# Order of the first patch tiles, split constants, stacked embedding rows and an earlier value unit in a ViT block on one core

**Trace summary.** The page is one execution under the profiler, slowest core; times in us unless marked ns, Lnnn a source line. Parts: engine busy times, 40 slices in busy tenths (PEclk is TensorE's granted clock), DMA queues, the critical chain, the costliest instruction groups (busy, mean ns, idle before and its releaser), DMA issues.

```text
span 188.2 us, 4236 instructions
## 1 busy us (share of the span) xinstructions
PE 181.1 (96%) x1569; PEld 163.7 (87%) x1569; DVE 115.3 (61%) x278; ACT 111.0 (59%) x382; POOL 83.5 (44%) x79
## 2 busy tenths in 40 slices
PE   7899999999999999998899999999999999999991
PEld 2588887899988888987799999999899999999991
DVE  0745664600266777788847778887457556655653
ACT  3155885166487766668859342675947665865700
POOL 1038859498023333335541034223315758394600
PEclk9999999999999999999999999999999999999997
DMA  5999917756500000029210048899019899321324
GB/s 180 361 408 414 354 26 212 165 138 260 186 5 0 0 3 0 5 51 386 81 73 26 0 158 290 288 388 349 2 22 347 253 340 373 75 28 17 72 78 129
DMA packets 18203, 30.79 MB, mean 164 GB/s; under 512 B 1630, under 2 KB 13621, under 8 KB 18091
## 3 DMA queue, kind: packets, MB, share of 16 engines
q1 hardware_dynamic: 16848, 28.77, 45.3%
q0 software_dynamic: 672, 0.59, 2.4%
q10 hardware_dynamic: 664, 1.18, 1.8%
HBM read 26.31 MB, written 1.80 MB: 149 GB/s over the span
## 4 chain that ended last, share of the span: by engine, by line
PE 79%; ACT 8%; DVE 5%; DMA 4%; issue 1%; DVEq 0%; SPq 0%; ACTq 0%
PE bank L1327 15%; PE bank L1343 12%; PE bank L1061 12%; PE bank L1163 8%; ACT e_sb L536 7%; PE bank L1035 7%; PE bank L1206 4%; DMA patches_sb<-patches 4%; PE bank L1143 3%; PE bank L1126 2%; DVE neg_max L742 2%; PE bank L1018 2%; PE bank L984 2%; PE bank L1114 1%; PE bank L1354 1%; PE bank L990 1%
## 5 line engine op out<-in xcount | busy, mean ns | idle before, releaser
L536 ACT ACTIVATE e_sb<-bank,neg_max 111x111 f32<-111x111 f32 (+1 forms) x96 | 31.7, 354 | 13.3 <-DVE neg_max L742 13.3
L392 POOL TENSOR_TENSOR e_sb<-e_sb,row_inv 111x444 f32<-111x444 f32 (+1 forms) x24 | 20.1, 845 | 35.9 <-DVE row_inv L761 35.9
L1327 PE MATMUL bank<-xe_sb,w 128*128 128x93 f32 x256 | 29.8, 275 | 0.2 <-issue 0.2
L1327 PEld LDWEIGHTS bank<-xe_sb,w 128*128 128x128 f32 x256 | 29.2, 192 | 0.5 <-issue 0.4
L424 POOL TENSOR_TENSOR w_lo<-w,w_hi 128x1024 fp32r<-128x1024 f32 x8 | 21.3, 2666 | 9.3 <-ACT w_hi L599 5.9
L599 ACT ACTIVATE w_hi<-w 128x1024 fp32r<-128x1024 f32 x16 | 16.0, 1050 | 9.7 <-PE bank L1343 9.7
L1061 PE MATMUL bank<-lnT_hi,w_hi 128*128 128x296 f32 x64 | 20.7, 324 | 0.2 <-DVE kT_sb L775 0.2
L536 ACT ACTIVATION_READ_ACCUMULATOR e_sb<-bank,neg_max 111x1 f32 (+1 forms) x96 | 20.8, 217 | 0.0
L640 ACT ACTIVATE bank<-bank,b_sb 128x93 f32<-128x93 f32 x64 | 15.8, 313 | 6.0 <-PE bank L1327 6.0
L1061 PE MATMUL bank<-lnT_hi,wqk_lo 128*128 128x296 f32 x64 | 19.2, 299 | 0.0
L1061 PE MATMUL bank<-lnT_lo,w_hi 128*128 128x296 f32 x64 | 19.0, 298 | 0.0
(11 more groups left out here) (161 smaller groups left out, 455.1 us busy)
## 6 DMA issues: line engine op xcount, KB each, us to landing
w<-w SPq DMA_DIRECT2D x16, 1024.0 KB, 7.4
patches_sb<-patches SPq DMA_DIRECT2D x4, 384.0 KB, 8.0
w_raw<-wv SPq DMA_DIRECT2D x1, 1024.0 KB, 10.8
w_raw<-wq SPq DMA_DIRECT2D x1, 1024.0 KB, 13.5
w_raw<-wk SPq DMA_DIRECT2D x1, 1024.0 KB, 16.2
wo_sb<-wo SPq DMA_DIRECT2D x1, 1024.0 KB, 18.5
wT_sb<-wT ACTq DMA_DIRECT2D x2, 384.0 KB, 5.2
b_sb<-b SPq DMA_DIRECT2D x1, 744.0 KB
```

Of the source, the lines that this page charges most:

```text
L392: pool.tensor_tensor(e, e, row_inv[0:n, g % 2, b, :].unsqueeze(2).to_broadcast([n, 4, n]), ALU.mult).then_inc(norm_ready, 1)
L536: act.activation(e_sb[0:n, g % 2, b, j, 0:n], score_bank(g, b)[0:n, j * W3:j * W3 + n], ACT.Exp, bias=neg_max[0:n, g % 2, b, j:j + 1], acc ...
L1327: last = mm(bank[UP_BANKS[q]][:, k * CAP:(k + 1) * CAP], w1_sb[e][:, c, hc * 128:(hc + 1) * 128], xe_sb[:, c, e, :], start=c == 0, stop=c ...
```

**Starting point.**

| what | value |
|---|---|
| median of 3 runs | 189.84 us |
| the profiled execution's own time | 190.04 us |
| its span in the trace | 188.2 us |
| mean granted TensorE clock | 0.994 of full |
| TensorE busy | 181.1 us (96%) |
| VectorE busy | 115.3 us (61%) |
| ScalarE busy | 111.0 us (59%) |
| GpSimd busy | 83.5 us (44%) |
| chain that ended last, share of TensorE | 79% |
| DMA share of the same chain | 4%, all of it the first patch loads |

**Task.**

```python
patches = patchify(x)                      # 16 x 36 patches of 768 numbers
proj = einsum('bnk,dk->bnd', patches, W) + b       # d = 256
h = concatenate([cls, proj], axis=1) + pos_embedding   # 16 x 37 = 592 tokens
ln = layernorm(h)
Q, K, V = ln @ Wq + bq, ln @ Wk + bk, ln @ Wv + bv # 16 heads of 64
h = h + softmax(Q K^T) V @ Wo + bo
h = h + moe(layernorm(h))                  # 8 experts, top 2, hidden 1024
```

**Patch.** Four things change. The loads of tiles 0 and 1 come in halves of three chunks, first halves of both ahead of the second halves, and TensorE takes them in that order. The constants come in two loads: identity and epsilon behind tile 2, the rest behind tile 4. The embedding rows are stored twice in one array (at partitions 0 and 64) beside the selection columns; the second copy is turned into the low part, so that one matmul adds both parts, and the selection matrix is spread over the images on the chip. The first value unit goes ahead of the transposes of tile 3.

```diff
@@ loads
             for i in range(2):
                 cs = slice(i * PC // 2, (i + 1) * PC // 2)
-                sp.dma_start(patches_sb[:, 0, cs, :], patches[:, 0, cs, :]).then_inc(patch0_in[i], 16)
-            for t in range(1, NT):
+                for t in range(SPLIT):
+                    sp.dma_start(patches_sb[:, t, cs, :], patches[:, t, cs, :]).then_inc(half_in[t][i], 16)
+            for t in range(SPLIT, NT):
                 sp.dma_start(patches_sb[:, t, :, :], patches[:, t, :, :]).then_inc(patches_in[t], 16)
-                if t == 2:
-                    sp.dma_start(const_sb[:, :], consts).then_inc(const_in, 16)
+                if t == SPLIT:
+                    sp.dma_start(const_sb[:, 0:C_TRI], consts[:, 0:C_TRI]).then_inc(ident_in, 16)
+            sp.dma_start(const_sb[:, C_TRI:C_END], consts[:, C_TRI:C_END]).then_inc(const_in, 16)
...
             act.dma_start(emb_sb[:, :], emb).then_inc(emb_in, 16)
-            act.dma_start(sel_sb[:, :], emb_sel).then_inc(emb_in, 16)
@@ ScalarE
-            act.activation(sel_r[:, :], sel_sb[:, :], ACT.Copy).then_inc(sel_ready, 1)
+            act.activation(sel_r[:, :].rearrange("p (i s) -> p i s", i=IMAGES),
+                           emb_sb[:, D:D + SEQ].unsqueeze(1).to_broadcast([ALL_ROWS, IMAGES, SEQ]), ACT.Copy).then_inc(sel_ready, 1)
@@ VectorE
-            dve.tensor_copy(emb_hi[:, :], emb_sb[:, :]).then_inc(emb_hi_ready, 1)
+            dve.tensor_copy(emb_parts[:, :], emb_sb[:, 0:D]).then_inc(emb_hi_ready, 1)
             dve.wait_ge(emb_hi_ready, 1)
-            dve.tensor_tensor(emb_lo[:, :], emb_sb[:, :], emb_hi[:, :].bitcast(f32), ALU.subtract).then_inc(emb_ready, 1)
+            dve.tensor_tensor(emb_parts[LOW_ROWS:ALL_ROWS, :], emb_sb[LOW_ROWS:ALL_ROWS, 0:D],
+                              emb_parts[LOW_ROWS:ALL_ROWS, :].bitcast(f32), ALU.subtract).then_inc(emb_ready, 1)
@@ TensorE
+            def embed_half(t, half):
+                n = TILES[t][1]
+                dst = bank[EMBED_BANKS[t]][0:n, 0:D]
+                pe.wait_ge(half_in[t][half], 16)
+                pe.wait_ge(wT_in[half], 16)
+                for c in range(half * PC // 2, (half + 1) * PC // 2):
+                    mm(dst, patches_sb[:, t, c, 0:n], wT_sb[:, c, :], start=c == 0, stop=False)
...
-                mm(dst, sel_r[:, s:s + n], emb_hi[:, :], start=False, stop=False)
-                mm(dst, sel_r[:, s:s + n], emb_lo[:, :], start=False, stop=True).then_inc(patch_mm, 1)
+                mm(dst, sel_r[:, s:s + n], emb_parts[:, :], start=False, stop=True).then_inc(patch_mm, 1)
...
-            embed(0)
-            for t in range(1, NT):
+            for half in range(2):
+                for t in range(SPLIT):
+                    embed_half(t, half)
+            pe.wait_ge(sel_ready, 1)
+            pe.wait_ge(emb_ready, 1)
+            for t in range(SPLIT):
+                add_rows(t)
+            pe.wait_ge(ident_in, 16)
+            for t in range(SPLIT, NT):
                 embed(t)
-                if t == 1:
-                    pe.wait_ge(sel_ready, 1)
-                    pe.wait_ge(emb_ready, 1)
-                    add_rows(0)
                 add_rows(t)
-                if t == 2:
-                    pe.wait_ge(const_in, 16)
-                if t >= 2:
-                    transpose_ln(t - 2)
-            transpose_ln(NT - 2)
-
+                transpose_ln(t - SPLIT)
             pe.wait_ge(h_ready, len(V_BANKS))
             project_v(0)
+            transpose_ln(NT - 2)
             project_v(1)
             transpose_ln(NT - 1)
```

More of the change, by code:

```diff
@@ L22 @@
 EMB_ROWS = SEQ + 2
+LOW_ROWS = 64
+ALL_ROWS = LOW_ROWS + EMB_ROWS
 TILES = [(s, min(128, TOKENS - s)) for s in range(0, TOKENS, 128)]
@@ L33 @@
 SPLIT = 2
-C_ID, C_TRI, C_ONE, C_SLOT, C_EXP, C_ML, C_MR, C_EPS, C_TOK, C_SPARE, C_END = 0, 128, 256, 384, 480, 488, 600, 712, 720, 730, 736
+C_ID, C_EPS, C_TRI, C_ONE, C_SLOT, C_EXP, C_ML, C_MR, C_TOK, C_SPARE, C_END = 0, 128, 136, 264, 392, 488, 496, 608, 720, 730, 736
 NEAR = 2
@@ L42, with build @@
 PARTS = 2 * EXPERTS + 2
-def build(nc, patches, wT, emb, emb_sel, consts, wq, wk, wv, bqk, bv, wo, bo, rw, rb, w1, b1, w2, b2, sums, out):
+def build(nc, patches, wT, emb, consts, wq, wk, wv, bqk, bv, wo, bo, rw, rb, w1, b1, w2, b2, sums, out):
     f32, f32r, bf16, u32 = mybir.dt.float32, mybir.dt.float32r, mybir.dt.bfloat16, mybir.dt.uint32
@@ L135, in build @@
         maskR = sb("maskR", [128, 4, W3], bf16)
[L136 to L140, removed]
+        emb_sb = sb("emb_sb", [ALL_ROWS, D + SEQ], f32)
+        sel_r = sb("sel_r", [ALL_ROWS, TOKENS], f32r, r_e + 4 * 2 * 1024)
+        emb_parts = sb("emb_parts", [ALL_ROWS, D], f32r, r_e + 4 * (2 * 1024 + TOKENS))
         bqk_sb = sb("bqk_sb", [128, 2, PAIRS], f32)
@@ L188, in sems @@
             return [sem(n) for n in names.split()]
-        const_in, emb_in, bv_in, bqk_in, wo_in, bo_in, router_in, b1_in, b2_in = sems(
-            "const_in emb_in bv_in bqk_in wo_in bo_in router_in b1_in b2_in")
+        const_in, ident_in, emb_in, bv_in, bqk_in, wo_in, bo_in, router_in, b1_in, b2_in = sems(
+            "const_in ident_in emb_in bv_in bqk_in wo_in bo_in router_in b1_in b2_in")
         wT_in = [sem(f"wT_in{i}") for i in range(2)]
-        patch0_in = [sem(f"patch0_in{i}") for i in range(2)]
+        half_in = [[sem(f"half_in{t}_{i}") for i in range(2)] for t in range(SPLIT)]
         emb_hi_ready, emb_ready, sel_ready, sqrt_table, exp_table = sems("emb_hi_ready emb_ready sel_ready sqrt_table exp_table")
@@ L473, in weight_high @@
                 act.activation(w_hi[:, i, c, cols], w_raw[:, i, c, cols], ACT.Copy).then_inc(w_hi_ready, 1)
-            act.wait_ge(emb_in, 32)
-            act.activation(sel_r[:, :], sel_sb[:, :], ACT.Copy).then_inc(sel_ready, 1)
+            act.wait_ge(emb_in, 16)
+            act.activation(sel_r[:, :].rearrange("p (i s) -> p i s", i=IMAGES),
+                           emb_sb[:, D:D + SEQ].unsqueeze(1).to_broadcast([ALL_ROWS, IMAGES, SEQ]), ACT.Copy).then_inc(sel_ready, 1)
             def copy_h(t):
@@ L487, in _ @@
             high_patches(3)
-            act.wait_ge(const_in, 16)
+            act.wait_ge(ident_in, 16)
             std_of(0)
@@ L510, in _ @@
             copy_lnT(4)
+            act.wait_ge(const_in, 16)
             act.activation(maskR[:, :, :], const_sb[:, C_MR:C_MR + W3].unsqueeze(1).to_broadcast([128, 4, W3]),
@@ L703, in _ @@
                    .then_inc(wT_lo_ready, 1)
-            dve.wait_ge(emb_in, 32)
-            dve.tensor_copy(emb_hi[:, :], emb_sb[:, :]).then_inc(emb_hi_ready, 1)
+            dve.wait_ge(emb_in, 16)
+            dve.tensor_copy(emb_parts[:, :], emb_sb[:, 0:D]).then_inc(emb_hi_ready, 1)
             dve.wait_ge(emb_hi_ready, 1)
-            dve.tensor_tensor(emb_lo[:, :], emb_sb[:, :], emb_hi[:, :].bitcast(f32), ALU.subtract).then_inc(emb_ready, 1)
+            dve.tensor_tensor(emb_parts[LOW_ROWS:ALL_ROWS, :], emb_sb[LOW_ROWS:ALL_ROWS, 0:D],
+                              emb_parts[LOW_ROWS:ALL_ROWS, :].bitcast(f32), ALU.subtract).then_inc(emb_ready, 1)
             dve.wait_ge(split_hi_ready, 1)
@@ L790, in early_max @@
                 return len(AT) < step <= WO_STEP
+            dve.wait_ge(const_in, 16)
             dve.wait_ge(bqk_in, 16)
@@ L972, in _ @@
             mm = pe.matmul
+            def embed_half(t, half):
[5 more added lines that the diff above has]
+                    mm(dst, patches_sb[:, t, c, 0:n], wT_sb[:, c, :], start=c == 0, stop=False)
             def embed(t):
-                s, n = TILES[t]
+                n = TILES[t][1]
@@ L976, in embed @@
                 dst = bank[EMBED_BANKS[t]][0:n, 0:D]
-                if t:
-                    pe.wait_ge(patches_in[t], 16)
+                pe.wait_ge(patches_in[t], 16)
+                pe.wait_ge(split_hi_ready, t - SPLIT + 1)
+                pe.wait_ge(wT_lo_ready, 2)
+                hi, lo = split_hi[:, t - SPLIT, :, 0:n], split_lo[:, t - SPLIT, :, 0:n]
                 for c in range(PC):
[L980 to L997, removed]
+                    mm(dst, hi[:, c, :], wT_hi[:, c, :], start=c == 0, stop=False)
@@ L999, in add_rows @@
+                    mm(dst, hi[:, c, :], wT_lo[:, c, :], start=False, stop=False)
+                if t == SPLIT:
+                    pe.wait_ge(split_lo0_ready, 1)
+                else:
+                    pe.wait_ge(split_lo_ready, t - SPLIT)
+                for c in range(PC):
+                    mm(dst, lo[:, c, :], wT_hi[:, c, :], start=False, stop=False)
             def add_rows(t):
@@ L1402, in constants @@
             c[row, C_MR:C_MR + W3][mine] = 0.0
-    sel = np.zeros((EMB_ROWS, IMAGES, SEQ), np.float32)
+    sel = np.zeros((EMB_ROWS, SEQ), np.float32)
     for i in range(SEQ):
-        sel[i, :, i] = 1.0
-        sel[SEQ if i else SEQ + 1, :, i] = 1.0
-    return c, sel.reshape(EMB_ROWS, TOKENS)
+        sel[i, i] = 1.0
+        sel[SEQ if i else SEQ + 1, i] = 1.0
+    return c, sel
```

(10 more changed lines are left out.)

**Effect.** The kernel now needs 6.4% more time.

The changed kernel takes 202.09 us (median of 4 runs, 201.90 to 202.38), the kernel before beside it 189.90 us: a ratio of 1.0643, 95% interval 1.0626 to 1.0660. The forecast was 188.5 us.

A forecast was written before the change was run, and what follows sets the result against it. The prediction took TensorE to bound the kernel and summed 0.7 (patch order) + 0.6 (stacked rows) + 0.1 (value unit first) = 1.4 us saved, or a little less, giving 188.5 us, range 188.0 to 189.2.

The forecast's parts named there:

- the stacked rows: In the row matmuls on TensorE: one matmul of 0.12 us gone per tile, five in all, saving 0.6 us.
- The rival that was named: Split patch loads in shorter rows land the last patch half and weights 2.5 us later: 190.3 us; slower given 0.06.
- The patch order: At the kernel's head, the halves end at 11.15 or 11.5 us instead of 11.88, saving 0.4 to 0.7 us.
- The value unit first: Ahead of tile 3's transposes: same matmuls, at most 0.1 us saved; low weights done by 19.38, wanted near 20.3 us.
- the step that had TensorE set the pace of what follows: Following stages: TensorE paces them or they start from its results, so nearly all of 1.4 us reaches the end.

**Why the prediction was wrong.**

**The main cause.** The change stores the embedding rows twice and loads them with one transfer of 103 rows. That number is prime, and by its packets the transfer runs on one of the 16 DMA engines. It lands at 22.95 us; the smaller transfers it replaces were in use from 8.78 us. TensorE stands still for 13.2 us before the matmuls that add those rows, and ScalarE and VectorE, which need the same load first, stand still with it. Three runs show it. The changed kernel with the same rows in two transfers of 64 and 39 took 188.58 us instead of 202.09 (this run is meant below by "with the load mended"). With three rows of zeros added (106 = 2 x 53) the rows landed at 13.30 us and it took 192.85 us. The kernel before, with nothing altered but its embedding load padded to 103 rows, took 207.04 us instead of 189.80.

**The step that failed.** The forecast priced the stacked rows as five matmuls of 0.12 us fewer, 0.6 us, and went no further. It looked at bytes only for the patch halves, and found those nearly the same; the rows of the embedding load, and thus how it is spread over the engines, were not looked at. It put the wait for that load at nothing without a reason: the rows were taken to be there when the halves are done, and came 12.3 us after that (10.68 to 22.95).

**The rival that was named.** The strongest way to a slower kernel was said to be split patch loads that slow the transfers, at 190.3 us. That did not happen: the four halves ended at 10.68 us, 1.2 us sooner than before. The value weights did land later in the changed kernel, 12.7 us after issue against 10.8, but not with the load mended (9.5), and nothing waited for them. The slower way was a transfer that the forecast never mentioned.

**The patch order.** The forecast saved 0.4 to 0.7 us. With the load mended the halves ended at 11.06 us instead of 11.88, 0.8 us sooner and without a gap between them: about the size that was forecast. That the order did it is not shown. In the kernel before with its embedding load padded to 103 rows, where the order was the old one, they ended at 10.77 us (5.18 + 5.59), without a gap either; in the changed kernel, whose embedding load was as slow, at 10.68. What else is in the queues moves that end as much as the forecast gave to the order.

**The stacked rows.** The mechanism held, the size did not. From tile 2's first row matmul to tile 3's TensorE took 2.95 us before (14.80 to 17.75) and 2.52 with the load mended (13.28 to 15.80): 0.43 us, where 0.12 was counted. The chain of waits splits it, before and then in the changed kernel (start us, us, what):

```profile
14.87 0.32 PE bank L1002
15.19 0.12 PE bank L1003
15.30 0.37 PE bank L1018 x2
```

```profile
28.54 0.12 PE bank L1007
28.66 0.22 PE bank L1022 x2
```

Before, the first 39-row matmul after the patch products held TensorE for 0.32 us and the second for 0.12, and the two transposes behind them for 0.37; in the changed kernel the one 103-row matmul takes 0.12 and the transposes 0.22. The matmul that is gone is 0.12 us of this; the rest had no term in the forecast.

**The value unit first.** The first value unit ahead of tile 3's transposes was counted at up to 0.1 us, with nothing new to wait for, since its weights were early enough. The weights were. But with the load mended TensorE waited for the normalised tiles 3 and 4 in turn, 0.24 and 0.41 us. It came to tile 2's transposes 2.7 us sooner, to the third value unit 1.6 us sooner, and the kernel's end moved by 1.2 us. So the step that had TensorE set the pace of what follows failed too: ScalarE and VectorE, with splitting and normalising, set it, and their chain began with the split of tile 2 at 9.76 us where it was 9.80. No run took the order of the value unit or the split of the constants back alone, so what each is worth stays open. That 188.58 us lies close to the forecast 188.5 is partly luck: a larger gain was partly given back.

**The clock.** During the pause the granted clock fell from its 2.4 GHz level to 1.2 GHz, which the forecast had no term for. From the first row matmul to tile 0's transposes TensorE took 4.64 us, and 2.70 with the load mended. The end of the kernel shows nothing of these 1.9 us: ScalarE started to split tile 2 13.81 us later than with the load mended, VectorE to normalise tile 4 13.80 us later, TensorE waited for that, and the span was 13.8 us longer.

**What to carry to other kernels.**

When a load changes its shape, look at its number of rows as well as its bytes: a prime or nearly prime number of partitions can put it on one engine, and a small transfer then becomes the last to land. Cut the load, as here into 64 and 39 rows, or pad the number to one with a larger divisor (106 rows, on two engines, gave back 9.2 of the 13.5 us; no run padded further), and check in the trace when the first consumer of that very load starts. A gain at the head of a pipeline is worth only what the next engine in the chain can follow; with the load mended the normalisation took back some 1.1 of TensorE's 2.7 us. The same holds for a loss: a slow stretch of one engine costs nothing where another engine, held by the same load, comes later still.

**What the runs showed of the hardware.**

- 117.9 KB on one DMA engine, beside a busy second queue, landed 21.27 us after issue; 121 KB (106 rows) on two engines after 11.62 us. The Trainium skill's rule (DMA: Bandwidth & Descriptors, Why a DMA increments its semaphore by 16 and not by 1) for how many engines a transfer gets agrees with the leftover packets in all the kernels: 1 for 103 rows, 2 for 106, and 29 (16 + 13) for 64 and 39 rows in two transfers.
- TensorE's granted clock fell from 1.00 to 0.50 of full (2.4 to 1.2 GHz) while it stood idle: after the halves ended at 10.68 us in the changed kernel it fell soon after 14 us; with 106 rows, where they ended at 11.37 us, it had fallen before 14 us, in a pause of 2.85 us; another run of that kernel shows a granted clock of 1.000 over its whole span. It came back during full work, at 28 us and between 17 and 21 us.
- A matmul over 39 partitions, directly behind one over 128, held TensorE for 0.32 us, the next for 0.12; over 103 partitions in the same place the cost was 0.12. What makes the difference was not isolated.
